# A graph-network layer: straight programs on all engines, 140 dense and 121 scattered edge groups instead of 145 and 116

**Profiler page.** The page is one execution under the profiler, slowest core; times in us unless marked ns, Lnnn a source line. Parts: engine busy times, 40 slices in busy tenths (PEclk is TensorE's granted clock), DMA queues, the critical chain, the costliest instruction groups (busy, mean ns, idle before and its releaser), DMA issues.

```text
span 1678.2 us, 85691 instructions
## 1 busy us (share of the span) xinstructions
PE 1516.0 (90%) x31952; PEld 1432.2 (85%) x31952; DVE 1444.2 (86%) x4839; ACT 1079.1 (64%) x2247; POOL 1156.4 (69%) x764
## 2 busy tenths in 40 slices
PE   4468999999999999999999999999999999999966
PEld 3258999999999999999999999999999998999954
DVE  7847889989899898988989888899898988989958
ACT  5177666666666676666666666666676666666603
POOL 5145767767677676776767767678676776767771
PEclk8699999999999999999999999999999999999987
DMA  5645666656566665665656666566665666656642
GB/s 179 224 95 99 105 104 106 119 103 105 102 107 122 103 109 102 109 113 110 105 100 109 111 112 106 103 104 110 114 109 104 106 107 113 107 106 106 106 104 70
DMA packets 274438, 185.85 MB, mean 111 GB/s; under 512 B 186143, under 2 KB 270364, under 8 KB 273241
## 3 DMA queue, kind: packets, MB, share of 16 engines
q1 hardware_dynamic: 173350, 151.95, 35.6%
q0 software_dynamic: 100656, 28.30, 24.2%
HBM read 146.95 MB, written 33.17 MB: 107 GB/s over the span
## 4 chain that ended last, share of the span: by engine, by line
PE 65%; DVE 11%; issue 11%; ACT 8%; DMA 2%; DVEq 1%; POOL 1%; SPq 0%; ACTq 0%; POOLq 0%
PE l_ps L1273 28%; PE l_ps L1259 20%; PE z_ps L1223 7%; ACT area L717 5%; PE z_ps L1235 4%; PE c_ps L1247 3%; DVE area L968 3%; DVE oh L953 2%; ACT r_d L700 2%; PE z_ps L1228 2%; DVE hots_d L915 1%; DVE same L922 1%; DMA sums<-vv,sidx 1%; DMA xs<-in_x 1%; DVE rank L889 1%
## 5 line engine op out<-in xcount | busy, mean ns | idle before, releaser
L540 POOL DMA_INDIRECT sums<-vv,sidx x696 | 1108.3, 1592 | 462.3 <-DVE sidx L945 207.9
L1273 PE MATMUL l_ps<-area 128*128 128x64 bf16 (+1 forms) x21750 | 823.1, 193 | 6.8 <-DVE area L968 6.5
L717 ACT ACTIVATE area<-l_ps 64x392 bf16<-64x392 f32 x1450 | 711.5, 491 | 156.3 <-PE l_ps L1259 127.9
L1273 PEld LDWEIGHTS l_ps<-area 128*128 128x128 bf16 x21750 | 772.7, 98 | 33.3 <-DVE area L968 9.3
L968 DVE TENSOR_SCALAR area<-iota,local 128x640 bf16<-128x640 int16 x1450 | 497.3, 406 | 49.0 <-issue 43.9
L1259 PE MATMUL l_ps<-r_d,oh 128*128 128x196 bf16 x4350 | 500.2, 249 | 20.9 <-issue 10.4
L1259 PEld LDWEIGHTS l_ps<-r_d,oh 128*128 128x128 bf16 x4350 | 345.9, 96 | 33.6 <-issue 14.1
L700 ACT ACTIVATE r_d<-z_ps 128x384 f32<-128x384 f32 x438 | 214.7, 490 | 214.3 <-PE z_ps L1235 199.8
L953 DVE TENSOR_SCALAR oh<-iota,rank 128x640 bf16<-128x640 int16 x876 | 296.3, 405 | 0.0
L975 DVE TENSOR_TENSOR dense<-l_ps,dense 128x325 f32<-128x325 f32 x290 | 141.7, 489 | 90.2 <-PE l_ps L1273 88.7
L1235 PE MATMUL z_ps<-r_d,minus_b 128*128 128x384 bf16 x292 | 99.8, 342 | 52.8 <-ACT r_d L700 33.2
(11 more groups left out here) (133 smaller groups left out, 772.2 us busy)
## 6 DMA issues: line engine op xcount, KB each, us to landing
ids_s<-ids SPq DMA_DIRECT2D x238, 192.0 KB
et_d<-in_e_t SPq DMA_DIRECT2D x148, 192.0 KB
ids_d<-ids SPq DMA_DIRECT2D x148, 192.0 KB
et_s<-in_e_t SPq DMA_DIRECT2D x119, 192.0 KB
sums<-vv,sidx POOLq DMA_INDIRECT x696
sums<-dense POOLq DMA_DIRECT2D x3, 1657.5 KB
wp_d<-p_table SPq DMA_DIRECT2D x296, 15.8 KB
wp_s<-p_table SPq DMA_DIRECT2D x238, 15.8 KB
```

Source lines behind the costliest of these rows:

```text
L540: nc.gpsimd.indirect_dma_start(out=sums[t][:, :], out_offset=bass.IndirectOffsetOnAxis(ap=index, axis=0), in_=rows, in_offset=None, comput ...
L717: ins = nc.scalar.activation(routed[on, t.div(MACRO).mod(2), first:second + 1:second - first, t.mod(MACRO), :], bank[on, :, :], ACT.Copy)
L1273: ins = nc.tensor.matmul(l2_ps[h][:, u * W:u * W + w], oh2[:, g, u * P:(u + 1) * P], rows[:, PARTS[r]:PARTS[r] + w], start=g % MACRO == 0 ...
```

**Old kernel.**

| | us |
|---|---|
| median of three runs | 1680.06 (1679.18 to 1685.59) |
| profiled execution, its own time | 1679.86 |
| its span | 1678.2 |
| PE busy | 1516.0 (90%) |
| DVE busy | 1444.2 (86%) |
| POOL busy | 1156.4 (69%) |
| ACT busy | 1079.1 (64%) |
| POOL, indirect DMAs of the scatter (L540), 696 of them | 1108.3 busy, 462.3 idle before them |

**Reference program.**

```
def _L0_gnn_ref(x, edge_index, edge_attr, ...):
    row, col = (edge_index[0], edge_index[1])
    msg = jnp.concatenate([x[col], edge_attr], axis=1)
    msg = jnp.maximum(msg @ W1a + b1a, 0.0) @ W1b + b1b
    summed = jax.ops.segment_sum(msg, row, num_segments=x.shape[0])
    counts = jax.ops.segment_sum(jnp.ones((row.shape[0],), msg.dtype), row, num_segments=x.shape[0])
    agg = summed / jnp.maximum(counts, 1.0)[:, None]
    h = jnp.concatenate([x, agg], axis=1)
    out = jnp.maximum(h @ W2a + b2a, 0.0) @ W2b + b2b
    return out

h = jnp.maximum(_layernorm(x, axis=-1), 0.0)
x = x + _L0_gnn_ref(h, edge_index, edge_attr_64, ...)
```

**Change tried.** The number of macros falls from 29 to 28, so 140 groups are dense and 121 scattered, and there are 145 cycles (140 with a dense group, then five that only sum) instead of 150. Each of the five cycles that fill now has a scattered group; before, two had. The 135 cycles that route and sum hold 114 scattered groups at even distances, five or six with one cycle without between; before, 140 such cycles held 112, four in every five. The last five cycles hold two, as before. The loop of ten cycles is gone: every engine's program is written out cycle by cycle with constants for the indices that came from the loop's register. `rank` keeps the size that the other branch (`general`, not taken here) wants.

```diff
-FIRST = (1, 0, 1, 0, 0)
-BODY = (1, 1, 1, 1, 0) * 2
+MACROS = 28
+DENSE = MACROS * MACRO
+SPARSE = 121
+FIRST = (1, 1, 1, 1, 1)
 LAST = (1, 0, 1, 0, 0)
-MACROS = 29
-TURNS = (MACROS - 1) // 2
-DENSE = MACROS * MACRO
-SPARSE = sum(FIRST) + TURNS * sum(BODY) + sum(LAST)
+EVEN = SPARSE - sum(FIRST) - sum(LAST)
+BODY = tuple((t + 1) * EVEN // (DENSE - MACRO) - t * EVEN // (DENSE - MACRO) for t in range(DENSE - MACRO))
...
-def cycles(eng, cycle, straight=False):
+def cycles(cycle):
 
 
     s = Count(0)
-    for q, n in enumerate(FIRST):
-        cycle(s, n, Count(q), True, False)
-        s = s.plus(n)
-
-    def turn(s, t):
-        for n in BODY:
-            cycle(s, n, t, True, True)
-            s, t = s.plus(n), t.plus(1)
-
-    if straight:
-        for i in range(TURNS):
-            turn(s.plus(i * sum(BODY)), Count(MACRO + i * len(BODY)))
-    else:
-        with eng.Fori(0, TURNS) as i:
-            turn(Count(s.base, sum(BODY), i), Count(MACRO, len(BODY), i))
-    s = Count(SPARSE - sum(LAST))
-    for q, n in enumerate(LAST):
-        cycle(s, n, Count(DENSE + q), False, True)
+    for t, n in enumerate(FIRST + BODY + LAST):
+        cycle(s, n, Count(t), t < DENSE, t >= MACRO)
         s = s.plus(n)
...
-        rank = sb("rank", [P, 2 * DT])
+        rank = sb("rank", [P, max(2 * DT, 3 * TPG * 3 * D // 2)])
...
-                cycles(sp, cycle)
+                cycles(cycle)
...
-                    cycles(pool, cycle)
+                    cycles(cycle)
...
-                    cycles(act, cycle)
+                    cycles(cycle)
...
-                    cycles(dve, cycle)
+                    cycles(cycle)
...
-                cycles(pe, cycle, straight=True)
+                cycles(cycle)
```

**Predicted.** Inside the cycles TensorE was taken as the limit (50.98 of 54 us busy), VectorE close behind (50.36). Terms -43 - 12 + 4 + 4 = -47 us gave 1,633 us, between 1,612 and 1,656.

**Effect.** Faster: a run takes 3.9% less time than it did.

The changed kernel took 1,615.68 us (median, 1,611.62 to 1,619.83) against 1,681.16 us, 65.5 us less by the medians; the ratio is 0.9606, with a 95% interval of 0.9589 to 0.9623, which makes 66 us. The time lies inside the range that was given, and the gain is some 18 us larger than the 47 forecast. The profiled execution, with a span of 1,621.8 us, took 1,623.5 us, more than any of the eight timed ones, so the stages of the two profiled executions show some 9 us less gain than the medians.

A forecast was written before the change was run, and what follows sets the result against it.

The forecast's parts named there:

- The mix: Middle cycles: 114 of 10.5 us and 21 of 9.2 us take 1,390 us, 43 us less than before.
- The loops: Middle cycles: some 23 us lost, likeliest to looping engines; straight programs return half, 12 us, since VectorE stays nearly full.
- The filling cycles: Cycles that fill, before the middle: three more scattered groups cost 3 x 1.4, 4 us.
- The end: Last cycles, GpSimd late: the last routing cycle now has a scattered group; the backlog costs about 4 us more.
- The rival: All 135 middle cycles: written-out VectorE stops for instructions every cycle, 11.3 us each; kernel about 1,780 us; slower given 0.04.
- GpSimd as the next limit: Middle cycles: GpSimd's few per cent of slack is used up by longer rows of scattered groups; left in the range.

**Why the prediction was right, and which terms were mis-sized.**

**The main cause.** The kernel became 66 us faster (ratio 0.9606) for two reasons of nearly equal size. Writing the programs out, with the old 145 dense and 116 scattered groups, took 35 us off (ratio 0.9791); five dense groups turned into five scattered ones took off 31 more (0.9791 to 0.9606). Of the 35, VectorE's program alone gave 24 (ratio 0.9857 with only VectorE written out), while the other engines written out and VectorE left in its loop gave none (1.0007).

**The mix: right.** The prediction counted cycles: 10.5 us with a scattered group, 9.2 without, so that 114 and 21 of them instead of 112 and 28 save 43 us in the middle part, where the kernel both routes and sums. With straight programs and the old schedule the middle took 1,420.76 us in its profiled execution; with the new schedule it took 1,384.99, 35.8 less, and with the new schedule in reverse order, its cycle without a scattered group last, 1,379.96, 40.8 less. By the ratios the new mix gave 31 us in all, after the filling and the last cycles had taken back 6.6 and 9.5: that makes some 47 for the middle. So it is 36 to 47 us, by the way of reckoning, around the 43 forecast.

**The loops: right in kind, three times too small.** The prediction found 1,457 us for the middle part, counted 1,434 for 112 cycles of 10.5 and 28 of 9.2 us, put the 23 us between them down to the looping engines, and expected half of it back, "since VectorE stays nearly full: 12 us". That term was mis-sized: it measured 35. Two errors are in it. First, the 10.5 us had been read from the looping kernel and held some of the loss already: with straight programs the scattered cycle is 10.38 us on average, and the middle of 1,420.76 us is 13 below the 1,434. All of the 23 came back, and these 13. Second, that VectorE stays nearly full did not keep the return small; how its load bears on the return no run varies. VectorE was not without slack either: in the kernel before it waited 58.4 us per 1,000 for TensorE. A better measure of the loss was the stops themselves, 34.0 us per 1,000, 43.9 in the middle part: the 24 us (18 to 30) that VectorE's program gave back are about half of them. The 11 us that the other engines' programs added to that stood in no row that the prediction used. At the end of each turn VectorE stopped twice, as this timeline of the kernel before shows (idle time before in brackets):

```profile
1489.31 0.49 DVE L975 TENSOR_TENSOR dense<-l_ps,dense 128x325 f32<-128x325 f32 x1
1491.97 0.98 DVE L968 TENSOR_SCALAR area<-iota,local 128x640 bf16<-128x640 int16 x3 [2.18 <-issue]
1494.28 0.68 DVE L968 TENSOR_SCALAR area<-iota,local 128x640 bf16<-128x640 int16 x2 [1.33 <-issue]
```

2.18 and 1.33 us, 3.5 together. One cycle behind each end of a turn took about 11.4 us instead of 10.4, and the cycles behind it were 0.2 to 0.35 us longer too; a turn of ten cycles took 104.02 us (1,456.25 / 14) with loops and 101.48 (1,420.76 / 14) without. TensorE's own list of waits shows little of this: in the middle part of the kernel before it names VectorE's masks for 6.5 us of the matmuls' idle time, a fraction of the 24 that VectorE's loop cost. With all programs written out VectorE waits longer for TensorE: 70.1 us per 1,000 for the sums in the changed kernel, 58.4 before.

The Trainium skill, page "Runtime: NRT & Kernel Launch", section "Instruction fetch mechanics", states that a taken branch to code outside the small window of fetched instructions has to wait for a DMA, while straight code is fetched ahead. The trace agrees: the stops stand at the end of each turn, the written-out VectorE has no wait for nothing shown above 0.4 us, and its loop accounted for about 60 of the 180 instruction packets (121 without it). The packets also stand where the stops are: between 1489.80 and 1494.28 us, the two stops above and the masks between them, the instruction queue brought four,

```profile
q14 instruction: 4, 0.03, 2.6%
```

and so it did at each of the 13 returns of the loop, two at each stop. With ScalarE, GpSimd and SyncE written out, 25 of VectorE's 26 stops had at least one. The queue does not tell for which engine a packet is, so it is not shown that a stop lasts until its packet has come.

**The filling cycles: +4 forecast, +6.6 measured.** The prediction priced three more scattered groups in the filling cycles at 1.4 us each, as in the middle. The five cycles took 50.07 us before and 56.62 after, 2.2 us for each group; in the kernel with the reverse order, which has the same five, 55.02, so 1.7. Why a group costs more there was not tested.

**The end: +4 forecast, +9.5 measured.** The prediction saw that the last routing cycle now has a scattered group and that GpSimd is last at the end; it took too little for the backlog. GpSimd needs at least six times 1.85 us, 11.1 us, for a group (a scatter of 1.55 us and 0.30 between), more than a cycle's 10.4, and at times it waits for a scatter that has not landed. So groups in a row build up a backlog, and the gap that would have cleared it came at the start of the middle part and not at its end. Behind the last gap of the changed kernel GpSimd began the first group 4.58 us after TensorE's combining matmul, and the seventh, the first of the last five cycles, 14.30 us after it. The way from that matmul to GpSimd's first work after the scatters, the bias add, grew from 31.30 to 40.79 us. With the same groups in reverse order, the gap last, it was 31.65, and the kernel took 1,609.10 us (ratio 0.955): the cause is shown.

**The rival: did not occur.** It had VectorE stop for its instructions in every cycle once its program is written out, for about 1,780 us. Written out, VectorE shows no such stop, alone or with all engines: none of its waits for nothing shown is above 0.4 us.

**GpSimd as the next limit: not yet.** The prediction feared that GpSimd's slack would be used up. It did shrink: GpSimd waited 96.0 us per 1,000 for VectorE's indices before and 28.3 after. But a scattered cycle in the middle part took 10.44 us, beside 10.38 with straight programs and the old schedule.

In sum, -43 - 12 + 4 + 4 was forecast. The pieces of the profiled executions, -36 - 35 + 7 + 9.5, make -55, beside the 56.4 us between the executions before and after; the medians lie 65.5 us apart, and no trace shows where the other 9 us are. That the time came out inside the range is in part luck: the loops gave back 23 us more than forecast, the filling and the last cycles cost some 8 us more, and the two errors offset each other in part.

**What to carry to other kernels.**

An idle gap that the profile puts down to "issue", with nothing shown to wait for, and that returned at the same instruction at every end of a loop's turn, was the price of the loop in this kernel. Add up the stops, and test with that one engine's program written out: of 43.9 us of stops VectorE gave back 24, and 35 came back with all engines written out. Take the length of an undisturbed cycle from a place that is truly undisturbed, or the loss is counted too small. When work is spread evenly over a run of cycles, look which cycle the rounding leaves empty: an engine that falls behind in every long run wants its gap just before the stage that waits for it.

**What the runs showed of the hardware.**

A loop of ten cycles on VectorE cost two stops at each of its 13 returns, 1.7 to 2.8 and 1.3 to 1.4 us in the kernel before, and more instruction packets, not fewer, than the same program written out 14 times (180 and 121). With the loops of ScalarE, GpSimd and SyncE written out and VectorE's kept, the stops were 1.5 to 2.8 and 1.7 to 2.5 us. These three loops cost nothing while VectorE's was there, and 11 us (4 to 18) once it was gone.
